# Packed constants, two load queues, earlier table stores, and a full-array spread with one-byte indices in a graph network on one core

## The chip, the core and the metric

The kernel runs on one core of a Trainium2 chip. Its time is the device time of one execution in microseconds; 1929.51 us is the median of three (1928.19, 1929.51 and 1930.03). A core has TensorE (PE; its weight loads are PEld in the profile), VectorE (DVE), ScalarE (ACT), GpSimd (POOL) and SyncE (SP), each with a program of its own, that wait for one another by semaphores. SP does no arithmetic: it issues DMAs. ACT and POOL can issue DMAs too, in order with their other work.

## The reference

There are 3125 nodes with 32 features, and 100,000 edges with 16 features, sorted by their target. Two layers follow each other. Both gather a node row for each edge, make a message from it, sum the messages by node, add the result to x and normalise.

```
# layer 0
edge_mats = (edge_attr_16 @ kernel + bias).reshape(e, 32, 32)
neighbors = x[dst]
transformed = einsum('eij,ej->ei', edge_mats, neighbors)
x = layernorm(x + segment_sum(transformed, src, n))
# layer 1
feat = concatenate([x[src], edge_attr_16], axis=1)
m = relu(feat @ W1.T + b1)
z = segment_sum(m, dst, n) / maximum(count, 1)     # mean by target
x = layernorm(x + relu(z @ W2.T + b2))
```

## The kernel before

Five parts run one behind the other, each a block in which every engine has its program: the preparation (the first `nc.Block`, L251 to L402), `message_stage` (layer 0's messages), `source_stage` (their sum by source), `hidden_stage` and `target_stage` (layer 1). All engines meet at the end of each block.

**Preparation.** The indices come in twice: as rows (100 partitions of 1000 edges, `rows_i`) and as columns (125 partitions, `col_i`). DVE makes from them, one step at a time (`step` waits for each instruction), the lowest target of every 125 edges (`piece_low`), the ids of which half of the nodes each index is in (`half_f`, `pick_16`) and the target less the lowest target of its piece (`near_16`, L373). These go to tables in DRAM (`row_table`, `half_table`), as do the first rows of every piece (`piece_first`). PE multiplies all of x with the layer's kernel in 25 tiles (L312), for which x stands transposed in four groups of 32 partitions (`x_cols_sb`, four equal DMAs, after POOL has cleared the tile); ACT copies the products out of PSUM (L322) and stores them as `edge_table`: for every node 17 rows (16 bond features and the bias) of 32 numbers. The bond features of the first 8000 edges are split in a high and a low part (`early_high` by ACT, `early_low` by POOL) for matmuls in the fp32r format, and stored to `bond_parts_dram`.

SP issues nearly every DMA of the block in the order in which L254 to L287 have them: target rows, x and kernel, early bonds, source rows, `starts`, columns; then, once DVE has given `tiles_known`, five small stores; when these have landed, five small loads; x itself in two pieces (L273, L274); 28 constants (`consts`, L276), many of them small and some stored into several groups of partitions; then the early bonds' parts (L278), `row_table` (L281 to L283) and `half_table` (L287). The constants that are matmul operands are rounded by ACT (L335), for which it waits for all of them.

**Layer 0.** `message_stage` takes 1000 edges at a time, a super; there are 100. As the edges are sorted, 125 edges (a piece) touch few nodes, and if every piece has targets within a span of `CLOSE_NODES` the close variant runs (it does for these inputs). Of each piece the 256 rows of `edge_table` from its first target on are loaded (`table_rows`, 8 pieces, half of them issued by SP and half by ACT, L790). In two chunks c of 128 rows:

- `spread` (PE, L880): the 32 parts of the bond features and a row of ones are spread over 128 rows. 500 edges stand in partitions 0 to 32 and the other 500 in 64 to 96; two matmuls of 33 rows each take them, into two PSUM banks.
- `product` (DVE, L825): a row is kept where its node is the edge's (`near == close_node`) and is zero elsewhere.
- `turn` (PE, L889): 16 matmuls of 125 edges, each into one of four groups of 32 columns, multiply the products with the table rows and sum over both chunks.

`send` (PE, L898) turns the result by two transposes, between copies of ACT (L842, L847). PE's order in one super s is: spread(s, 0), turn(s-1, 0), spread(s, 1), send(s-2), turn(s-1, 1). SP loads `bonds` (two DMAs) and `near` (one, broadcast over 128 partitions) for two supers at a time (L798 to L806), after waiting until the slot is free (L802); there are four slots. Behind the first 8 supers the bond features are split on the way: for every four supers POOL loads a chunk (L934), ACT rounds it (L856, in its program behind the table loads of the second super of four), POOL subtracts (L939) and issues two stores (L943), and it waits for their landing before it loads the next.

## Time and profile before

| | us |
|---|---|
| median of three runs (lowest, highest) | 1929.51 (1928.19, 1930.03) |
| the profiled execution | 1931.87 |
| its span, first to last instruction | 1930.3 |
| PE busy in the span | 1736.0 |
| DVE busy | 1407.5 |
| ACT busy | 1111.9 |
| POOL busy | 611.2 |

The page of the profile gives sums and shares of one execution. A busy share is a mean over stages with different limits, so the rows further down are by stage. In the timeline a row is a run of like instructions on one engine: its start, how long it took from the first start to the last end, their count, and in brackets the idle time ahead of it with what ended it. Matmuls overlap and their ends are modelled, so that the distance from start to start tells more than the length. Rows that end in q belong to an engine's queue of issues.

### The profile page before, as it was taken

Reading aid. Unit: us, or ns where it says so; the run is one execution under the profiler, and the core shown is the slowest. Engines: PE = TensorE matmul, PEld = TensorE weight load, DVE = VectorE, ACT = ScalarE, POOL = GpSimd, SP = SyncE. Lnnn points to the kernel's source line nnn. Section 1 sums busy time; section 2 is a strip of 40 time slices with the busy share of each in tenths; the row PEclk is TensorE's granted clock in tenths of the full one; section 3 lists DMA queues with packets and bytes.
Section 4 is the critical chain, followed back from the end, with each engine's and each line's share of the span. In section 5 each row is a group of like instructions: output and inputs, shape, how many; then the busy total and the mean of one; then the engine's idle time right before and its main releaser. Section 6 shows DMA issues by size and latency. Waiting matters only on the chain. (4 is left out here: it accounts for less than half of the span.)

```text
span 1930.3 us, 39962 instructions
## 1 busy us (share of the span) xinstructions
PE 1736.0 (90%) x11550; PEld 1347.2 (70%) x11551; DVE 1407.5 (73%) x1644; ACT 1111.9 (58%) x1632; POOL 611.2 (32%) x513
## 2 busy tenths in 40 slices
PE   4099999999799999999999959999999999999674
PEld 3055555555599999999999946666666666666564
DVE  3156666666699999999999656777777767766784
ACT  4022222221399999999999725665666666665561
POOL 1011111111000000000000058888888888887000
PEclk9999999999999999999999969999999999999655
DMA  8588888888100000000000034444444434443000
GB/s 213 143 207 202 200 203 205 204 204 202 40 1 0 0 0 0 0 0 0 0 0 0 1 80 91 98 100 90 96 95 92 99 92 98 92 93 73 1 0 9
DMA packets 201681, 160.48 MB, mean 83 GB/s; under 512 B 156483, under 2 KB 179637, under 8 KB 201518
## 3 DMA queue, kind: packets, MB, share of 16 engines
q1 hardware_dynamic: 113838, 112.19, 22.6%
q0 software_dynamic: 26928, 27.77, 7.8%
q10 hardware_dynamic: 60880, 20.10, 4.7%
q8 instruction: 16, 0.26, 0.1%
q14 instruction: 19, 0.16, 0.0%
HBM read 137.27 MB, written 22.19 MB: 83 GB/s over the span
## 5 line engine op out<-in xcount | busy, mean ns | idle before, releaser
L1136 PE MATMUL src_sums_ps<-src_place,src_masked 125*128 125x400 f32 x3200 | 582.6, 344 | 5.7 <-DVE src_place L1097 5.7
L1136 PEld LDWEIGHTS src_sums_ps<-src_place,src_masked 125*128 125x128 f32 x3200 | 582.2, 188 | 6.5 <-DVE src_masked L1090 6.4
L1380 POOL DMA_INDIRECT node_rows_m<-hidden_table,src_id_m x400 | 524.8, 1312 | 122.1 <-issue 117.2
L1401 DVE TENSOR_SCALAR pick_m<-index_m,node_id 128x1000 fp32r<-128x1000 int16 x550 | 422.9, 820 | 188.7 <-PE gather_ps_m L1532 176.8
L1532 PE MATMUL gather_ps_m<-pick_m,pair_parts 128*128 128x500 f32 x1300 | 395.5, 420 | 9.6 <-DVE pick_m L1401 9.6
L825 DVE SCALAR_TENSOR_TENSOR product_m<-near_m,close_node,spread_ps_m 128x1000 f32<-128x1000 int16 x200 | 250.9, 1255 | 180.4 <-PE spread_ps_m L880 178.6
L1058 ACT ACTIVATE src_place<-node_iota,src_quarter_col 125x800 fp32r<-125x800 int16 x300 | 287.7, 959 | 52.9 <-PE src_sums_ps L1136 52.2
L1097 DVE TENSOR_SCALAR src_place<-node_iota,src_quarter_col 125x800 fp32r<-125x800 int16 x500 | 298.7, 631 | 10.6 <-PE src_sums_ps L1136 3.3
L1532 PEld LDWEIGHTS gather_ps_m<-pick_m,pair_parts 128*128 128x128 f32 x1300 | 226.9, 193 | 100.1 <-issue 41.9
L1064 ACT ACTIVATE src_place<-src_place 125x800 fp32r<-125x800 f32 x300 | 247.5, 857 | 0.0
L1090 DVE TENSOR_TENSOR src_masked<-src_parts,src_quarter_mask 125x2048 fp32r<-125x2048 f32 x100 | 228.4, 2284 | 0.1
L880 PE MATMUL spread_ps_m<-bonds_m,spread_close_sb 33*128 33x500 f32 x400 | 156.7, 781 | 54.6 <-DMA bonds_m<-bond_parts_dram 53.2
L1205 POOL MEMSET src_w_blocks<- 128x192 f32 x1 | 0.3, 263 | 632.7 <-POOLq L1047 632.7
L1423 ACT ACTIVATE hidden_m<-hidden_ps_m,b_sb 48x500 f32<-48x500 f32 x200 | 134.2, 671 | 84.9 <-PE hidden_ps_m L1494 45.6
L847 ACT ACTIVATE messages<-spread_ps_m 125x256 f32 (+1 forms) x100 | 38.4, 384 | 229.8 <-PE spread_ps_m L898 210.0
L880 PEld LDWEIGHTS spread_ps_m<-bonds_m,spread_close_sb 33*128 33x128 f32 x400 | 57.2, 284 | 129.3 <-issue 93.2
L1503 PE MATMUL hidden_ps_m<-identity_sb,node_rows_m 125*48 125x125 f32 x800 | 108.2, 279 | 39.2 <-DMA node_rows_m<-hidden_table,src_id_m 39.1
L1503 PEld LDWEIGHTS hidden_ps_m<-identity_sb,node_rows_m 125*48 125x48 f32 x800 | 82.2, 125 | 77.5 <-DMA node_rows_m<-hidden_table,src_id_m 54.6
L1413 ACT ACTIVATE pick_m<-index_m,node_id 128x1000 fp32r<-128x1000 int16 x100 | 112.3, 1123 | 11.6 <-DMA index_m<-row_table 8.3
L1427 ACT ACTIVATE turned_m<-turned_ps_m 128x250 f32<-128x250 f32 x100 | 38.1, 381 | 129.2 <-PE turned_ps_m L1470 129.2
L889 PE MATMUL turned_ps_m<-product_m,table_rows_m 128*32 128x125 f32 x1600 | 106.2, 415 | 0.6 <-DMA table_rows_m<-edge_table 0.6
L889 PE MATMUL send_ps_m<-product_m,table_rows_m 128*32 128x125 f32 x1600 | 106.0, 415 | 0.0
(145 smaller groups left out, 1501.4 us busy)
## 6 DMA issues: line engine op xcount, KB each, us to landing
near_m<-row_table SPq DMA_DIRECT2D x50, 500.0 KB, 5.0
table_rows_m<-edge_table ACTq DMA_DIRECT2D x400, 32.0 KB, 3.4
table_rows_m<-edge_table SPq DMA_DIRECT2D x400, 32.0 KB, 3.5
bonds_m<-bond_parts_dram SPq DMA_DIRECT2D x100, 125.0 KB, 3.3
index_m<-row_table SPq DMA_DIRECT2D x50, 250.0 KB
bond_m<-bond_parts_dram SPq DMA_DIRECT2D x100, 125.0 KB
bond_m<-bond_parts_dram SPq DMA_DIRECT2D x200, 62.5 KB
mask_m<-half_table SPq DMA_DIRECT2D x100, 125.0 KB
```

What stands on the lines that cost most here:

```text
L825: nc.vector.scalar_tensor_tensor(out=by_group(product[:, slot % 2, c, :]), in0=by_group(near[:, slot, :]), scalar=close_node[:, c:c + 1], ...
L880: last = nc.tensor.matmul(spread_ps[:, SUPER_GROUPS * c + k, 0:GROUP], spread_close_sb[rows, c, :], bonds[rows, slot // 2, slot % 2, :], s ...
L889: last = nc.tensor.matmul(to[w * D:(w + 1) * D, j * PIECE:(j + 1) * PIECE], table_rows[:, slot, q, c, :], product[:, slot % 2, c, q * PIEC ...
L1058: nc.scalar.activation(place[:, t, :], node_iota[:, 0:QUARTER_NODES], ACT.Abs, bias=src_quarter_col[:, bass.ds(s * BATCH + t, 1)], scale=- ...
L1064: nc.scalar.activation(made, made, ACT.Relu, bias=1.0, scale=-1.0).then_inc(act_placed, 1)
L1090: nc.vector.tensor_tensor(masked[:, slot % SLOTS, :, :, :], parts[:, slot % 2, :, :].unsqueeze(2).to_broadcast(shape), quarter_mask[:, bas ...
L1097: nc.vector.tensor_scalar(place[:, t, :], node_iota[:, 0:QUARTER_NODES], src_quarter_col[:, bass.ds(s * BATCH + t, 1)], None, ALU.is_equal ...
L1136: last = nc.tensor.matmul(sums_ps[:, a, b, 0:HALF_QUARTER], masked[:, slot, t, 2 * a:2 * a + 2, :].rearrange("p q c -> p (q c)"), place[:, ...
L1380: pool.indirect_dma_start(node_rows[:, slot, t, :], None, hidden_table, bass.IndirectOffsetOnAxis(src_id[:, at:at + 1], 0)).then_inc(rows_ ...
L1401: nc.vector.tensor_scalar(pick[:, pick_slot(h), :], index[:, slot, :], node_id[:, h:h + 1], None, ALU.is_equal).then_inc(pick_ready, 1)
L1503: last = nc.tensor.matmul(hidden_ps[0:HID, k, t * EDGE_TILE:(t + 1) * EDGE_TILE], node_rows[:, slot, k * GROUP_TILES + t, :], identity_sb[ ...
L1532: last = nc.tensor.matmul(gather_ps[:, slot * SUPER_GROUPS + k, 0:GROUP], pair_parts[:, h, :, :, :].rearrange("p a s d -> p (a s d)"), pic ...
```

## The change

Six things are done.

1. The constants come packed from the host. `consts` (128 rows of 465 numbers: kernel, bias, W2, b2, sum matrices, identity, ids, b1) and `shapes` (128 rows of 992 numbers: the operands that ACT rounds) take one DMA each, zeros included, and the single tiles are views of them. POOL clears less.
2. x arrives laid out in 7 tiles of 128 partitions (`x_tiles`), and the kernel four times over (`node_kernel`): one DMA each for four. ACT's queue issues these two and the early bonds at its start; SP's has the rows, columns and the packed constants.
3. On SP the table stores stand right behind the small loads, ahead of the early bonds' parts and of x; `node_iota` and x come later, `half_table` last.
4. The spread uses the full array: `bonds` has the 32 parts in partitions 0 to 31, ones in partition 32 and zeros in 33 to 127, for all 1000 edges of a super in one row, and the two matmuls of a chunk have 128 rows each and run into the same two banks.
5. POOL clears all of `bonds` and then sets its row of ones, one behind the other, and SP waits for both ahead of its first bonds. One DMA of 32 partitions replaces the two of `bonds`.
6. The near indices have one byte: `near_8` in the preparation, `near_table` in DRAM and `near` in layer 0 are uint8 for int16.

```diff
@@ tiles of the preparation
-        x_cols_sb = sb(ctx, "x_cols_sb", [128, NODES], F32)
+        x_tiles_sb = sb(ctx, "x_tiles_sb", [128, -(-NODE_TILES // EDGE_PS), NODE_TILE], F32)
-        near_16 = sb(ctx, "near_16", [PREP, PER * GROUP], I16)
+        near_8 = sb(ctx, "near_8", [PREP, PER * GROUP], U8)
...
@@ SP in the preparation
                 sp.dma_start(rows_i[:, 0, :], by_prep(dst_rows)).then_inc(rows_loaded, 16)
-                sp.wait_ge(cols_cleared, 1)
-                for g in range(EDGE_PS):
-                    sp.dma_start(x_cols_sb[g * D:(g + 1) * D, 0:N], x_cols).then_inc(kernel_loaded, 16)
-                    sp.dma_start(node_kernel_sb[g * D:(g + 1) * D, :], node_kernel).then_inc(kernel_loaded, 16)
-                sp.dma_start(early_whole[:, :], by_segment(bond_rows[:, 0:EARLY])).then_inc(early_loaded, 16)
                 sp.dma_start(rows_i[:, 1, :], by_prep(src_rows)).then_inc(rows_loaded, 16)
                 sp.dma_start(starts[:, :], span_starts.partition_broadcast(PREP)).then_inc(rows_loaded, 16)
                 sp.dma_start(col_i[:, 0, :], src_cols).then_inc(cols_loaded, 16)
                 sp.dma_start(col_i[:, 1, :], dst_cols).then_inc(cols_loaded, 16)
+                sp.dma_start(shapes_sb[:, :], shapes).then_inc(consts_loaded, 16)
+                sp.dma_start(consts_sb[:, :], consts).then_inc(consts_loaded, 16)
...
+                sp.wait_ge(rows_ready, 1)
+                sp.dma_start(by_prep(near_table[0, :]), near_8[:, :]).then_inc(rows_stored, 16)
+                sp.dma_start(by_prep(row_table[ROWS_DST, :]), pick_16[:, 0, :]).then_inc(rows_stored, 16)
+                sp.dma_start(by_prep(row_table[ROWS_SRC, :]), pick_16[:, 1, :]).then_inc(rows_stored, 16)
+                sp.wait_ge(early_split, 2)
+                sp.dma_start(by_segment(bond_parts_dram[0:BOND, 0:EARLY]), early_high[:, :].bitcast(F32)).then_inc(early_stored, 16)
+                sp.dma_start(by_segment(bond_parts_dram[BOND:, 0:EARLY]), early_low[:, :].bitcast(F32)).then_inc(early_stored, 16)
+                sp.dma_start(node_iota[:, :], node_row.partition_broadcast(EDGE_TILE)).then_inc(nodes_loaded, 16)
                 sp.wait_ge(cleared, 1)
                 sp.dma_start(node_feats[:, 0:FULL, :], ...
                 sp.dma_start(node_feats[0:TAIL, FULL, :], ...
-                for to, of in consts:
-                    sp.dma_start(to, of).then_inc(consts_loaded, 16)
...
                 sp.wait_ge(halves_ready, 2)
...
@@ ACT in the preparation
+                act.dma_start(node_kernel_sb[:, :], node_kernel).then_inc(kernel_loaded, 16)
+                act.dma_start(x_tiles_sb[:, :, :], x_tiles).then_inc(kernel_loaded, 16)
+                act.dma_start(early_whole[:, :], by_segment(bond_rows[:, 0:EARLY])).then_inc(early_loaded, 16)
                 act.wait_ge(early_loaded, 16)
...
-                act.wait_ge(consts_loaded, 16 * len(consts))
+                act.wait_ge(cleared, 1)
+                act.wait_ge(consts_loaded, 32)
...
@@ layer 0
-        near = sb(ctx, name("near"), [128, TABLE_SLOTS, SUPER], I16)
+        near = sb(ctx, name("near"), [128, TABLE_SLOTS, SUPER], U8)
-        bonds = sb(ctx, name("bonds"), [128, PAIR_SLOTS, 2, GROUP], F32R)
+        bonds = sb(ctx, name("bonds"), [128, PAIR_SLOTS, 2, SUPER], F32R)
...
+                if first_use(s):
+                    sp.wait_ge(ones_set, 2)
                 if not early(s, TABLE_SLOTS):
                     sp.wait_ge(product_done, s * CLOSE_CHUNKS - (TABLE_SLOTS - 2) * CLOSE_CHUNKS)
                     sp.sem_inc(slot_free, 1)
-                parts = bond_parts_dram[:, bass.ds(start, 2 * SUPER)].rearrange("b (s k e) -> b k s e", s=2, k=SUPER_GROUPS)
-                for k in range(SUPER_GROUPS):
-                    sp.dma_start(bonds[k * HALF_ROWS:k * HALF_ROWS + SPLIT * BOND, pair, :, :].bitcast(F32), parts[:, k, :, :]).then_inc(bond_loaded[pair], 16)
+                sp.dma_start(bonds[0:SPLIT * BOND, pair, :, :].rearrange("b s e -> b (s e)").bitcast(F32), bond_parts_dram[:, bass.ds(start, 2 * SUPER)]).then_inc(bond_loaded[pair], 16)
...
                 for k in range(SUPER_GROUPS):
-                    rows = slice(k * HALF_ROWS, k * HALF_ROWS + BOND_ROWS)
-                    last = nc.tensor.matmul(spread_ps[:, SUPER_GROUPS * c + k, 0:GROUP], spread_close_sb[rows, c, :], bonds[rows, slot // 2, slot % 2, :],
-                                            start=True, stop=True)
+                    last = nc.tensor.matmul(spread_ps[:, SUPER_GROUPS * c + k, 0:GROUP], spread_close_sb[:, c, :],
+                                            bonds[:, slot // 2, slot % 2, k * GROUP:(k + 1) * GROUP], start=True, stop=True)
...
-            pe.wait_ge(ones_set, SUPER_GROUPS)
+            pe.wait_ge(ones_set, 2)
...
-            for k in range(SUPER_GROUPS):
-                at = k * HALF_ROWS + SPLIT * BOND
-                nc.gpsimd.memset(bonds[at:at + 1, :, :, :].bitcast(F32), 1.0).then_inc(ones_set, 1)
+            nc.gpsimd.memset(bonds[:, :, :, :].bitcast(F32), 0.0).then_inc(ones_set, 1)
+            pool.wait_ge(ones_set, 1)
+            nc.gpsimd.memset(bonds[SPLIT * BOND:SPLIT * BOND + 1, :, :, :].bitcast(F32), 1.0).then_inc(ones_set, 1)
```

## Rows read from the trace of the kernel before

**Rows 1.** Windows: us, busy time per engine (instructions), granted clock, DMA share, GB/s.

```profile
0.00:86.40 86.40, 20.36 (x100) 16.55 (x101) 22.32 (x43) 21.66 (x35) 7.15 (x16) 1.00 0.67 176
...
91.10:508.90 417.80, 413.31 (x3800) 225.11 (x3800) 250.91 (x200) 88.60 (x223) 69.97 (x91) 1.00 0.81 195
508.90:1930.30 1421.40, 1302.35 (x7650) 1105.57 (x7650) 1134.28 (x1401) 1001.62 (x1375) 529.88 (x404) 0.93 0.20 44
```

**Rows 2.** Timeline of the preparation: start us, us, engine (q: queue), line, operation.

```profile
21.18 2.58 DVE L352 CAST rows_f<-rows_i 100x2000 f32<-100x2000 int32 x1 [21.18 <-DMA starts<-span_starts]
...
41.93 1.85 ACT L331 ACTIVATE halves<-half_f 100x2000 bf16<-100x2000 f32 x1
...
45.37 6.57 SPq L274 DMA_DIRECT2D node_feats<-x  x1
51.98 0.85 SPq L276 DMA_DIRECT2D close_node<-close_col  x1
...
67.62 0.78 SPq L276 DMA_DIRECT2D spread_bond_f<-spread_bond  x2
...
76.20 4.70 SPq L287 DMA_DIRECT2D half_table<-halves  x4
86.36 3.57 POOL L928 MEMSET bonds_m<- 1x2000 f32 x2 [63.65 <-issue]
```

**Rows 3.** Timeline of PE alone, one super of layer 0.

```profile
309.78 0.79 PE L880 MATMUL spread_ps_m<-bonds_m,spread_close_sb 33*128 33x500 f32 x2
310.49 1.06 PE L889 MATMUL turned_ps_m<-product_m,table_rows_m 128*32 128x125 f32 x16
311.49 0.79 PE L880 MATMUL spread_ps_m<-bonds_m,spread_close_sb 33*128 33x500 f32 x2
312.20 0.79 PE L898 MATMUL spread_ps_m<-identity_sb,turned_m 128*125 128x128 f32 x2
312.92 1.06 PE L889 MATMUL turned_ps_m<-product_m,table_rows_m 128*32 128x125 f32 x16
313.91 0.79 PE L880 MATMUL spread_ps_m<-bonds_m,spread_close_sb 33*128 33x500 f32 x2
```

**Rows 4.** Windows of L1136 alone, 400-column matmuls: PE busy (count), PEld, clock.

```profile
520.00:525.00 5.00, 5.00 (x17) 4.95 (x16) 1.00 0.00 0
526.00:531.00 5.00, 5.00 (x29) 5.00 (x29) 1.00 0.00 0
```

**Rows 5.** Timeline of PE alone in the hidden stage, first place.

```profile
1253.31 1.20 PE L1532 MATMUL gather_ps_m<-pick_m,pair_parts 128*128 128x500 f32 x2
1254.44 1.06 PE L1470 MATMUL turned_ps_m<-hidden_m,w_sb 128*32 128x250 f32 x8
```

**Rows 6.** Windows, all engines: the granted clock is third from the end.

```profile
1252.40:1255.60 3.20, 3.20 (x16) 1.42 (x14) 0.74 (x1) 0.03 (x1) 2.59 (x3) 0.50 0.12 16
```

**Rows 7.** Timeline of PE alone in the hidden stage, second place.

```profile
1406.28 0.71 PE L1532 MATMUL gather_ps_m<-pick_m,pair_parts 128*128 128x500 f32 x2
1406.92 0.63 PE L1470 MATMUL turned_ps_m<-hidden_m,w_sb 128*32 128x250 f32 x8
1407.48 1.17 PE L1532 MATMUL gather_ps_m<-pick_m,pair_parts 128*128 128x500 f32 x4
```

**Rows 8.** Waits of SP's queue, 110 to 510 us: total, times, longest.

```profile
SPq L802 <- DVE product_m L825: 26.2, 31, 1.2
```

**Rows 9.** Timeline of all engines from 300 to 318 us, layer 0.

```profile
300.17 0.62 ACT L856 ACTIVATE chunk_high_m<-chunk_whole_m 128x500 fp32r<-128x500 f32 x1 [2.28 <-issue]
...
310.99 0.60 POOL L934 DMA_DIRECT2D chunk_whole_m<-bond_rows  x1 [6.97 <-issue]
...
313.92 0.91 SPq L805 DMA_DIRECT2D bonds_m<-bond_parts_dram  x2
...
316.73 0.62 ACT L856 ACTIVATE chunk_high_m<-chunk_whole_m 128x500 fp32r<-128x500 f32 x1 [2.30 <-issue]
```

**Rows 10.** DMA issues, 110 to 510 us: count, KB each, median us to landing.

```profile
chunk_whole_m<-bond_rows POOLq DMA_DIRECT2D x22, 250.0 KB, 4.5
```

More of the change, by code:

```diff
@@ L1777, in laid_out, with full @@
     sum_parts[PARTS * D, D] = 1
+    groups = 128 // D
+    x_tiles = np.zeros((-(-nodes // (groups * NODE_TILE)) * groups * NODE_TILE, D), np.float32)
+    x_tiles[:x.shape[0]] = x
+    x_tiles = x_tiles.reshape(-1, groups, NODE_TILE, D).transpose(1, 3, 0, 2).reshape(groups * D, -1, NODE_TILE)
+    def full(block, at=0):
+        rows = np.zeros((128, block.reshape(block.shape[0], -1).shape[1]), np.float32)
+        rows[at:at + block.shape[0]] = block.reshape(block.shape[0], -1)
+        return rows
```

105 lines of the change are left out of this document (43 added, 62 removed).

## The prediction

> **What bounds the kernel now.** I read the busy time by stage first [rows 1]. The span of 1930.3 us falls into the preparation (0 to 86.4 us), a start-up of 4.7 us, layer 0's loop over 100 supers of 1000 edges (91.1 to 508.9), and the later stages (508.9 to 1930.3). The change touches the code of the first three, so the 1421.4 us of the last are carried over.
>
> In the preparation no engine is busy: PE 20, DVE 22, ACT 22 of 86.4 us [rows 1]. SP's queue sets the end [rows 2]: it issues in program order, it stalls 6.57 us on the small piece of x at 45.37, it spends 51.98 to 68.40 on the constants, and only then stores the tables, the last (halves) at 76.20 to 80.90. Yet DVE had its first input only at 21.18, and ACT had the halves ready at 43.78.
>
> In the loop PE is busy 413.3 of 417.8 us, DVE 251, ACT 89, POOL 70 [rows 1]: PE is the bound. One super takes 313.91 - 309.78 = 4.13 us of PE [rows 3]: first spread pair 0.71, turn 0.99, second spread pair 0.72, send 0.72, turn 0.99.
>
> Now the clock, where the page misleads. The column of the granted clock says 1.00 through the preparation and layer 0 [rows 1], but the matmuls say otherwise. In the source stage it says 1.00 too, while 17 matmuls of 400 columns start or run in 5.00 us at 520 to 525 and 29 at 526 to 531 [rows 4]: about 0.33 and 0.18 us each, thus 1.2 and 2.4 GHz. The record evidently begins with the first change, near 525, and what lies ahead of it is shown as full. Layer 0's own forms agree with the low level: one column at 1.2 GHz is 0.83 ns, and a 500-column pass is 0.417 us. In the hidden stage a full-array pair of 500 columns ahead of a column-tiled phase takes 1254.44 - 1253.31 = 1.13 us where the clock is 0.50, and 1406.92 - 1406.28 = 0.64 where it is full [rows 5 to 7]. Layer 0's pair (two half-array matmuls side by side) takes 0.71 = 0.417 + 0.29 of loading and draining: the low level. So all 417.8 us run at 1.2 GHz.
>
> **The change part by part, layer 0.** (a) The spread pair becomes two full-array matmuls one after the other. At the low clock the first pair costs 1.13 for 0.71, +0.42 [rows 3, 5]. The second pair is followed by the send, which is full-array too, so one change of tiling goes. No row of before shows this junction at the low clock; pair and send cost between 1.13 + 0.72 = 1.85 (nothing saved) and two passes of 0.417, two of 0.213 and one load and drain of 0.29 = 1.55. I take 1.55, as the full-array matmuls of the hidden stage follow each other without a gap. Low-clock super: 1.13 + 0.99 + 1.55 + 0.99 = 4.66 us (bound 4.96).
> (b) At the high clock: first pair 0.64, a turn 0.56 (eight matmuls of 250 columns in four column tiles have the columns of our sixteen of 125: 1407.48 - 1406.92) [rows 7], second pair and send 0.85 (passes of 0.42 and 0.21, one load and drain of 0.64 - 0.42 = 0.22), turn 0.56: 2.61 us. PE would no longer be the bound.
> (c) Which level will it be? Ahead of the rise at 525 PE ran full-array matmuls back to back [rows 4]. In layer 0 it never ran dry and still stayed low; there the array streams for 0.417 x 2 + 0.833 x 2 + 0.427 = 2.93 of 4.13 us, with 33 of each 64 rows in use in the spread, and drains between five tilings. After the change it streams 0.417 x 4 + 0.833 x 2 + 0.427 = 3.76 of 4.66 us at the low level, with all rows addressed. In the hidden stage the clock came back from 0.50 with such a mixture of full-array and column-tiled phases (eight column-tiled between two runs of full-array at 1253 to 1256) [rows 5, 6]. I expect the rise early in the loop, and that it holds.
> (d) What is late next, at the high clock. DVE: two products of 250.91/200 = 1.25 us [rows 1], 2.51 a super; the one-byte index leaves the count of elements. SP: it waited 26.2 of 400 us at its wait for a free pair (31 times) [rows 8], so it works some 3.86 us a super; one bonds issue in each pair of supers goes (two span 0.91 us, so one about 0.52 with its register work) [rows 9], leaving 3.60. The bond chunks: each four supers, ACT's split at 300.17 leads over POOL's subtraction and the two stores' landing to the next load at 310.99, 10.82 us, and that load lands in 4.5 [rows 9, 10]: 15.3 us a chunk, 3.83 a super, now hidden under the 16.56 between two splits. Most of it are DMA landings; the near broadcast falls from 500 KB to 250 a pair, so they may shorten (0.3 to 0.8 us a chunk); I keep 15.3. So the loop goes at about 3.83 a super, 0.30 less: 22 chunk intervals give 22 x (16.56 - 15.3) = 28, the ten supers behind the last chunk at SP's 3.6 or so give 4: -32. Bounds: 3.6 a super throughout (-53), and 4.03 if the landings lengthen (-10).
> (e) The start: POOL clears 128x4000 and then sets the row of ones. The two memsets of 1x2000 took 3.57 [rows 2], both on one row and so 0.88 ns an element whatever the partitions; now 3.5 + 3.5 = 7.0, and SP waits for both ahead of the first bonds, with near and its table rows queued behind. Before, bonds went out at once and the first spread stood at 91.1, 4.7 us into the block. Now 7.1 plus 3.9 for issue and landing: +6.3 (bounds +3 and +8).
>
> **Preparation.** Loads go out from 1 us on both queues, and x in 0.46 MB where four copies had 1.56. Rows come first: DVE starts when both and the starts have landed, at about 10 for 21.18 (3.5 MB of loads at the 195 GB/s of the loop's row, half of it ahead; bounds 8 and 15). ACT's edge copies wait for the early bonds, which were ninth in SP's order and are third in ACT's now: some 6 us earlier, and the halves follow at 38 for 43.8. On SP the constants' 16.4 us shrink to two issues under the loads, beside DVE's work; the table stores (6.3 us of issue) go ahead, under the edge stores. What is left is DMA time: 0.67 x 86.4 = 58 us of all sixteen engines [rows 1], less some 5 for the copies of x. So it can't end before about 54, and if SP's 6.57 stall recurs and the halves (4.7 issue, 4 landing) come last, near 58. I take 58: -28 (bounds 50 and 70: -36 and -16). That the stores compete with the edge stores is in this.
>
> Sum: 1930.3 - 28 + 6 - 32 = 1876 of span. The profiled run took 1931.9, 2.4 over the median of 1929.5; so the median becomes about 1876 (1929.5 - 54 = 1875.5).
>
> **Rivals.** A, the forecast: the clock rises and holds, 1876, own range 1846 to 1908: preparation -36 to -16, start +3 to +8, loop -53 to -10, not all at one end.
> B: it rises and falls back again and again, since PE at 2.61 of 3.83 us now waits for a third of the time. For: nothing in layer 0 of before had such waits while the clock was up, so no row shows that it holds there. Against: the later stages, where PE waits at times too, have 0.93 as their mean clock [rows 1]. A half at 4.66 and half at 3.83 gives 4.2 a super, but low stretches are partly hidden by the four slots: about 4.1, -3, so 1905. The Trainium skill, "TensorE: Matmul & The Clock Gate", Part 1, says that idle gaps between bursts bring the low rate back; by that this rival would be it, if the gaps of a loop of 3.83 us are long enough, which no row here shows.
> C, the slower one: the clock never rises. Place: layer 0's spread; price: 4.66 - 4.13 = 0.53 a super (up to 0.83), +53 to +83 on 100; with -22 from the rest 1960 to 1990. It decides from about 60 of 100 supers at the low clock (0.53 x 60 = 32 against 0.3 x 40 + 22). For: 410 us of busy PE have not raised it. Against: (c). The Trainium skill speaks for it and against the change: "TensorEngine Tiling (Array Packing)", Performance Considerations, has contractions of up to 64 rows run two at a time in row tiles; by that alone giving the tiling up is a loss, and the time is this rival's, 1960 or more. The trace agrees as far as the pair goes: 0.71 side by side, 1.13 in turn at the same clock.
> D: the preparation saves nothing, as DMA holds it (edge stores, then tables), with the loop as in A: 1904.
>
> **How the numbers follow.** Chances: A 0.70, B 0.10, C 0.15, D 0.05. Likeliest 1876. The range of 1846 to 1930 holds nearly all of A, B and D, and leaves C out: some 8 in 10. About 0.2% (4 us) is what a measurement of this kernel can tell. Faster 0.80, same 0.04, slower 0.16.
>
> **What would show it.** The clock's first record, or the spacing of the full-array pair in the loop (0.64 for 1.13), shows A or C. PE's waits for bonds and products, and POOL's chunk loads 15.3 us apart, show (d); if they stand 14.4 apart, SP is the bound. DVE's first step at 10, the block's end at 58 and the first spread at 69 show the rest. Wrong would be: a low clock in the loop, a chunk interval above 16, or a preparation that ends behind 70.

## The result, and the profile after

| | before | after |
|---|---|---|
| median, us (lowest, highest) | 1929.77 (1928.19, 1931.46) | 1904.59 (1898.33, 1906.12) |
| ratio to before | | 0.9862 (0.985 to 0.9875) |
| span of the profiled execution | 1930.3 | 1903.0 |
| preparation, to the first clearing of `bonds` | 86.4 | 67.9 |
| from there to the first spread | 4.8 | 10.6 |
| layer 0's loop, to the last send | 417.4 | 405.5 |
| the rest | 1421.8 | 1418.9 |

The kernel became faster by 25 us (1.4%) where 54 (2.8%) were forecast. The time lies inside the range. One of the four executions of the kernel called "queues spread" below was in a slow state (5085 us) and is left out of its figures. The ends of the parts are read from the first `bonds` clearing, the first spread and the last transpose in each timeline. Windows of after over nearly the same stretches, columns as in [rows 1]:

```profile
0.00:67.87 67.87, 20.31 (x100) 16.50 (x101) 22.01 (x43) 21.54 (x35) 3.53 (x9) 1.00 0.70 210
67.87:78.48 10.61, 0.00 (x0) 0.03 (x1) 0.00 (x0) 0.00 (x0) 7.60 (x3) 1.00 0.41 92
78.48:483.00 404.52, 319.78 (x3798) 195.18 (x3798) 247.53 (x200) 77.53 (x221) 69.88 (x91) 0.85 0.80 170
483.00:1903.00 1420.00, 1297.34 (x7656) 1103.62 (x7652) 1142.97 (x1401) 1000.11 (x1376) 529.58 (x404) 0.93 0.20 44
```

In the loop PE is busy 320 of 404.5 us, where it was 413 of 418 [rows 1]. It got faster and then had to wait: the granted clock is 0.85 on the mean, and this time the record covers the loop, since its first entry stands at 86.6, 8 us behind the first spread. The loop nevertheless became only 12 us shorter.

The timeline of the preparation after, against [rows 2]:

```profile
13.44 1.20 DVE L341 CAST rows_f<-rows_i 100x2000 f32<-100x2000 int32 x1 [13.44 <-DMA starts<-span_starts]
...
33.24 0.29 SPq L261 DMA_DIRECT2D near_table<-near  x1
...
38.85 1.85 ACT L319 ACTIVATE halves<-half_f 100x2000 bf16<-100x2000 f32 x1
39.80 19.93 SPq L270 DMA_DIRECT2D node_feats<-x  x1
...
59.78 3.56 SPq L274 DMA_DIRECT2D half_table<-halves  x4
67.87 3.43 POOL L912 MEMSET bonds_m<- 128x4000 f32 x1 [48.21 <-issue]
71.36 3.42 POOL L914 MEMSET bonds_m<- 1x4000 f32 x1
...
74.81 0.33 SPq L792 DMA_DIRECT2D bonds_m<-bond_parts_dram  x1
...
78.48 2.01 PE L866 MATMUL spread_ps_m<-bonds_m,spread_close_sb 128*128 128x500 f32 x4 [42.56 <-DMA bonds_m<-bond_parts_dram]
```

DVE starts 8 us earlier and the tables are stored at 33, but SP then spends 19.93 us on issuing the small piece of x, and the halves, ready at 40.7, go out at 59.78. The two clearings take 6.9 us, and the first spread stands behind them.

PE alone, one super at the high clock (compare [rows 3]; L866 is the spread, L875 the turn and L884 the send, whatever tile name the trace gives their output):

```profile
470.40 0.72 PE L866 MATMUL spread_ps_m<-bonds_m,spread_close_sb 128*128 128x500 f32 x2
471.05 0.64 PE L875 MATMUL send_ps_m<-product_m,table_rows_m 128*32 128x125 f32 x16
471.62 0.72 PE L866 MATMUL spread_ps_m<-bonds_m,spread_close_sb 128*128 128x500 f32 x2
472.18 0.38 PE L884 MATMUL spread_ps_m<-consts_sb,turned_m 128*125 128x128 f32 x2
472.49 0.64 PE L875 MATMUL send_ps_m<-product_m,table_rows_m 128*32 128x125 f32 x16
473.05 0.71 PE L866 MATMUL spread_ps_m<-bonds_m,spread_close_sb 128*128 128x500 f32 x2
```

A super takes 473.05 - 470.40 = 2.65 us of PE, against 4.13. What holds it up are the waits of after from 100 to 480 us (engine, line, what it waited for: total, times, longest):

```profile
ACT chunk_high_m L843 <- DMA chunk_whole_m<-bond_rows: 126.9, 22, 7.3
...
PE spread_ps_m L884 <- ACT turned_m L829: 78.5, 25, 5.3
```

ACT stands in front of every one of the 22 chunks until it has landed, for at least 4.0 us and at most 7.3. So no step of the ring waits for PE, and the ring runs at its own pace. Behind that wait in ACT's program are the copies (L829) that PE's send needs. In this timeline of all engines of after the chain is seen at one chunk (compare [rows 9]):

```profile
290.64 0.62 ACT L843 ACTIVATE chunk_high_m<-chunk_whole_m 128x500 fp32r<-128x500 f32 x1 [7.33 <-DMA chunk_whole_m<-bond_rows]
...
291.85 0.79 PE L884 MATMUL spread_ps_m<-consts_sb,turned_m 128*125 128x128 f32 x2 [5.35 <-ACT turned_m L829]
...
300.36 0.60 POOL L920 DMA_DIRECT2D chunk_whole_m<-bond_rows  x1 [5.89 <-issue]
...
305.67 0.62 ACT L843 ACTIVATE chunk_high_m<-chunk_whole_m 128x500 fp32r<-128x500 f32 x1 [4.00 <-DMA chunk_whole_m<-bond_rows]
```

Between the third and the last but one of the 23 chunks the loads stand 16.59 us apart on the mean, where they stood 16.52 apart before. The ring (load, landing, ACT, POOL, stores, their landing, the next load) thus paces the loop at the same interval that PE had set before. It is not the interval that I worked out: the median landing of the chunk went from 4.5 [rows 10] to 5.8 us. DMA issues of after, 100 to 480 us:

```profile
near_m<-near_table SPq DMA_DIRECT2D x46, 250.0 KB, 4.1
chunk_whole_m<-bond_rows POOLq DMA_DIRECT2D x22, 250.0 KB, 5.8
```

The loop's gain is at its end. From the issue of the last chunk's load to the last send it took 34.5 us, where it had taken 49.2, so 14.7 less, while the part ahead of it took 2.8 more. The last supers have no ring ahead of them, and PE goes through them faster than before.

### The profile page after: what moved, and what is told of

Its sections match the earlier page's. It is cut to its first block and busy times, and to the rows that moved or that the text cites. A ratio compares the mean times of both kernels' runs of the same rounds, so it can differ in the third digit from the quotient of the medians.

```text
span 1903.0 us, 39792 instructions
## 1 busy us (share of the span) xinstructions
PE 1637.4 (86%) x11550; PEld 1315.3 (69%) x11551; DVE 1412.5 (74%) x1644; ACT 1099.2 (58%) x1632; POOL 610.6 (32%) x507
## 5 line engine op out<-in xcount | busy, mean ns | idle before, releaser
L1387 DVE TENSOR_SCALAR pick_m<-index_m,consts_sb 128x1000 fp32r<-128x1000 int16 x550 | 431.7, 836 | 177.4 <-PE gather_ps_m L1518 165.0
L812 DVE SCALAR_TENSOR_TENSOR product_m<-near_m,consts_sb,spread_ps_m 128x1000 f32<-128x1000 uint8 x200 | 247.5, 1255 | 190.6 <-PE spread_ps_m L866 153.0
L866 PE MATMUL spread_ps_m<-bonds_m,spread_close_sb 128*128 128x500 f32 x400 | 163.1, 493 | 48.0 <-DMA bonds_m<-bond_parts_dram 45.2
L1409 ACT ACTIVATE hidden_m<-hidden_ps_m,consts_sb 48x500 f32<-48x500 f32 x200 | 134.0, 670 | 82.0 <-PE hidden_ps_m L1480 45.6
L1489 PE MATMUL hidden_ps_m<-consts_sb,node_rows_m 125*48 125x125 f32 x800 | 107.4, 278 | 43.5 <-DMA node_rows_m<-hidden_table,src_id_m 43.5
L1489 PEld LDWEIGHTS hidden_ps_m<-consts_sb,node_rows_m 125*48 125x48 f32 x800 | 81.8, 124 | 81.7 <-DMA node_rows_m<-hidden_table,src_id_m 61.4
L866 PEld LDWEIGHTS spread_ps_m<-bonds_m,spread_close_sb 128*128 128x128 f32 x400 | 68.8, 215 | 95.5 <-issue 93.6
L1399 ACT ACTIVATE pick_m<-index_m,consts_sb 128x1000 fp32r<-128x1000 int16 x100 | 112.2, 1122 | 11.0 <-DMA index_m<-row_table 7.7
L884 PE MATMUL spread_ps_m<-consts_sb,turned_m 128*125 128x128 f32 x200 | 49.1, 333 | 79.8 <-ACT turned_m L829 79.5
L884 PEld LDWEIGHTS spread_ps_m<-consts_sb,turned_m 128*125 128x125 f32 x200 | 41.2, 223 | 100.2 <-ACT turned_m L829 93.8
```

The source lines that it names most:

```text
L812: nc.vector.scalar_tensor_tensor(out=by_group(product[:, slot % 2, c, :]), in0=by_group(near[:, slot, :]), scalar=close_node[:, c:c + 1], ...
L866: last = nc.tensor.matmul(spread_ps[:, SUPER_GROUPS * c + k, 0:GROUP], spread_close_sb[:, c, :], bonds[:, slot // 2, slot % 2, k * GROUP:( ...
L1387: nc.vector.tensor_scalar(pick[:, pick_slot(h), :], index[:, slot, :], node_id[:, h:h + 1], None, ALU.is_equal).then_inc(pick_ready, 1)
L1409: nc.scalar.activation(hidden[0:HID, k, :], hidden_ps[0:HID, k, 0:GROUP], ACT.Relu, bias=b1_sb[:, 0:1]).then_inc(relu_done, 1)
L1489: last = nc.tensor.matmul(hidden_ps[0:HID, k, t * EDGE_TILE:(t + 1) * EDGE_TILE], node_rows[:, slot, k * GROUP_TILES + t, :], identity_sb[ ...
```

## The experiments

The numbers by part, read from the profiled execution of each kernel in the same way as in the first table (us); the medians are those of all its timed runs, and the last column is the mean from the third chunk load to the last but one:

| kernel | median | preparation | start | loop | chunk loads apart |
|---|---|---|---|---|---|
| before | 1929.8 | 86.4 | 4.8 | 417.4 | 16.5 |
| after | 1904.6 | 67.9 | 10.6 | 405.5 | 16.6 |
| after, run again | 1900.9 | 70.4 | 10.6 | 398.0 | 16.3 |
| early chunk load | 1877.5 | 69.5 | 10.7 | 379.1 | 15.3 |
| old spread | 1911.5 | 69.1 | 3.6 | 418.1 | 16.5 |
| old spread and early load | 1911.9 | 70.0 | 3.6 | 417.8 | 16.5 |
| two-byte near | 1910.1 | 67.8 | 10.6 | 410.1 | 16.8 |
| spread from 33 rows | 2001.6 | 69.5 | 10.6 | 498.7 | 19.8 |
| x by GpSimd | 1898.0 | 69.7 | 10.7 | 397.8 | 16.2 |
| x behind the halves | 1900.6 | 68.4 | 10.6 | 400.4 | 16.4 |
| queues spread | 1895.8 | 66.6 | 10.7 | 401.0 | 16.5 |
| early load, x by GpSimd, clearing by pairs | 1873.5 | 70.0 | 7.2 | 374.7 | 15.2 |
| early load, queues, clearing by pairs | 1869.8 | 66.4 | 7.3 | 381.0 | 15.6 |
| early load, table loads 3 and 5 | 1981.0 | 71.0 | 10.3 | 479.4 | 19.4 |

My theory is that the clock's rise took PE off the bound, that the ring of chunks took its place, and that in the preparation SP's queue was the limit. The rivals: the gain of the loop comes from the smaller near transfer, not from the clock; and in the preparation the transfers themselves are the limit.

**The chunk's load earlier.** POOL issues the load of the next chunk right behind the stores of this one, ahead of the wait for their landing.

```diff
+                if more:
+                    load(i + 1)
...
-            with pool.Fori(1, BOND_CHUNKS) as i:
-                load(i)
+            with pool.Fori(1, BOND_CHUNKS - 1) as i:
                 split(i)
+            split(BOND_CHUNKS - 1, False)
```

> The changed kernel with one step moved: POOL issues the load of the next bond chunk right behind the two stores of this one, ahead of its wait for their landing. Theory 1 (the loop of layer 0 is held by the ring load, split, store, landing, load: 16.6 us for four supers in the changed kernel, with ACT waiting for the load in every chunk): ACT's wait for the chunk load (126.9 us between 100 and 480 us) all but goes, SP's issues become the bound at about 3.6 us a super, the loop falls from 404 to about 365 us, the kernel from 1905 to about 1865. The dips of the clock become fewer, as PE no longer waits 5 us in each chunk. Theory 2 (the loop is held by the transfers themselves, with 0.80 of the DMA time taken): the waits move to the table rows or bonds and the time stays within 8 us of 1905.

Measured: 1877.5 us (1872.9 to 1887.26), 0.9733 (0.9693 to 0.9773) of before. Waits from 100 to 440 us, and the chunk's landing among the DMA issues:

```profile
ACT chunk_high_m L843 <- DMA chunk_whole_m<-bond_rows: 14.1, 6, 3.2
...
PE spread_ps_m L866 <- DMA bonds_m<-bond_parts_dram: 60.5, 18, 6.1
...
chunk_whole_m<-bond_rows POOLq DMA_DIRECT2D x21, 250.0 KB, 7.8
```

The wait for the chunk falls from 126.9 us to 14.1, though its landing takes 7.8 us now, and the loop goes from 405.5 (398.0 in the other run) to 379.1. So the ring was what bounded the changed loop. The next wait in line takes part of it back: PE now waits 60.5 us for bonds. They land in 5.0 us where they took 3.5, and SP, which waits only 15.6 us in those 340, has little time left to issue them earlier. The chunk's longer landing comes with its place behind the two stores in POOL's queue: it is 7.6 us with the old spread and the early load too.

**The old spread.** The changed kernel, with the spread of the kernel before (and its bonds tile, two DMAs a pair and two short memsets); preparation and one-byte near stay.

```diff
-                                            bonds[:, slot // 2, slot % 2, k * GROUP:(k + 1) * GROUP], start=True, stop=True)
+                    rows = slice(k * HALF_ROWS, k * HALF_ROWS + BOND_ROWS)
+                    last = nc.tensor.matmul(spread_ps[:, SUPER_GROUPS * c + k, 0:GROUP], spread_close_sb[rows, c, :],
+                                            bonds[rows, slot // 2, slot % 2, :], start=True, stop=True)
```

> The changed kernel with the spread of before: bonds in two half arrays of 33 rows, two DMAs, a row of ones each, no clearing; the one-byte indices and the preparation stay. Theory 1 (the gain of layer 0 came from the clock, which the full-array spread raised): no rise of the clock in the loop, 4.13 us a super, loop near 417 us, start-up 5 us, so 1903 + 13 - 6 = 1910 us. Theory 2 (the loop's time is set by the chunk ring and the clock is beside the point): the loop stays at 404 us, and the kernel gets 6 us faster than the changed one, near 1898.

Measured: 1911.5 us (1909.43 to 1913.73), 0.9901 (0.9877 to 0.9925). The window of its loop, from the first spread to the last send:

```profile
72.73:490.87 418.14, 413.29 (x3800) 225.08 (x3800) 251.19 (x200) 86.53 (x222) 70.79 (x92) 1.00 0.71 165
```

It is the loop of before to within a microsecond (PE 413.29 busy), although the DMA share fell from 0.81 to 0.71 with the smaller near. The 1.00 is again the stretch ahead of the clock's first record, which stands at 507.5 here, behind the loop. So the smaller transfer alone gives nothing, and without the full-array spread and its clock the loop gains nothing. The chunk's load lands in 4.4 us here (100 to 480 us), as before (4.5), and in 5.8 in the changed kernel: it is the new spread, not the smaller near, that comes with the longer landing.

**Old spread with the early load.** Both edits above.

> Two changes at once: the spread of the kernel before (two half-array matmuls side by side per chunk, one-byte near indices kept), and each bond chunk's load issued right behind the stores of the chunk before. The first alone gave 1911.5, the second alone, on the full-array spread, 1877.5. Theory 1 (at the low clock TensorE's 4.13 us for a super of edges are the bound, and the ring of chunks is hidden below it at 16.5 us for 4 supers; only the high clock uncovers the ring): the early load brings nothing here, 1909 to 1912, loop 417 us. Rival (the ring paces the loop in both, and the low clock costs something else): the loop falls to 390 or less and the time to 1885 or less.

Measured: 1911.9 us (1910.65 to 1913.78), loop 417.8. The early load is worth 19 to 26 us of loop at the high clock and nothing at the low one: PE's 4.13 us a super hide the ring there. The two edits depend on one another, and the change had only the first.

**Two-byte near indices.** `near_table`, `near_8` and `near` in int16 again.

> The changed kernel with two-byte near indices (500 KB for 250 a pair of supers). Theory 1 (the ring is made of DMA landings, which grow with the traffic beside them): the chunk load and the stores land later by some 0.5 us in sum, 17.1 us a chunk, +12 us, near 1917. Theory 2 (the landings grew because SP's and ACT's transfers now come in bursts behind each chunk, whatever their size): within 4 us of the changed kernel, 1905.

Measured: 1910.1 us (1908.67 to 1912.67), 0.9896 (0.9872 to 0.9919). The two ratios of the changed kernel are 0.9862 and 0.9845, so the byte is worth 0.34 to 0.51%, some 7 to 10 us, with the full-array spread; the intervals of the first and of this one just meet. So the gain is small beside the scatter. Near lands in 6.0 us, for 4.1 and 5.2 in the two runs of the changed kernel. The ring takes 16.8 us a chunk, for 16.6 and 16.3, and the time lies between the two theories. So near's bytes lengthen the ring a little, but the chunk's load lands in 5.9, for 5.8 and 5.5: twice the bytes don't move it as the step from before did. In these runs the byte pays only where the ring is uncovered.

**The spread from 33 rows.** The full-array spread in turn, but its matmuls take rows 0 to 32 alone, in which all that is not zero stands. Columns, order and clearing are unchanged.

```diff
-spread_close_sb[:, c, :], bonds[:, slot // 2, slot % 2, k * GROUP:(k + 1) * GROUP]
+spread_close_sb[0:SPLIT * BOND + 1, c, :], bonds[0:SPLIT * BOND + 1, slot // 2, slot % 2, k * GROUP:(k + 1) * GROUP]
```

> The changed kernel, but the two spread matmuls of a chunk take only the 33 rows in use (they still follow each other in one half of the array; the clearing stays). It tells what raised the clock. Theory 1 (the rows that a matmul addresses): the clock stays at 1.2 GHz through the loop, 4.7 us a super or more, 1970 us. Theory 2 (that PE streams for longer, since the pair runs in turn): the clock rises as in the changed kernel and the time stays near 1905.

Measured, in a single run: 2001.6 us. PE alone, one super:

```profile
301.55 1.20 PE L866 MATMUL spread_ps_m<-bonds_m,spread_close_sb 33*128 33x500 f32 x2
...
303.67 1.20 PE L866 MATMUL spread_ps_m<-bonds_m,spread_close_sb 33*128 33x500 f32 x2
304.80 0.79 PE L884 MATMUL spread_ps_m<-consts_sb,turned_m 128*125 128x128 f32 x2
...
306.51 0.79 PE L866 MATMUL spread_ps_m<-bonds_m,spread_close_sb 33*128 33x500 f32 x1
```

4.96 us a super, PE busy 495.34 of 498.27 us, and the clock's first record only at 595.1. The same columns stream through the array as in the changed kernel, which had its rise after 8 us; only the rows differ. 4.96 is the upper bound that I gave for rival C: the second spread and the send are 1.13 and 0.72 here, with nothing saved between them; this send shows another form (128*125) than the spread ahead of it (33*128). The 97 us between this kernel and the changed one are the rise and the saving at this junction together; at the forecast's 4.66 us a super for all rows at the low clock, an estimate, some 30 of them would be the junction (4.96 for 4.66).

**x by GpSimd.** The two loads of x leave SP's queue and go out behind POOL's clearings.

> The changed kernel, with the two loads of x into node_feats issued by GpSimd right behind its four clearings, rather than by SP behind node_iota. In the changed kernel SP spent 19.93 us on the second of them (39.80 to 59.73) and issued the four half tables only then, though ScalarE had had them since 40.7; the block ended at 67.87. Theory 1 (the stall of SP's queue set the block's end): the half tables go out at about 41 to 44 and their writes end the block at 55 to 58; the time falls by 10 to 13 us, to about 1893. Theory 2 (the transfers themselves are the limit: edge table stores, broadcasts and x fill the 16 engines until then, and the stall only shows it): the block ends at 65 or later and the time stays within 3 us of 1904.6.

Measured: 1898.0 us (1890.75 to 1901.17), 0.9818 (0.9793 to 0.9843). Timeline:

```profile
42.65 7.63 SPq L272 DMA_DIRECT2D half_table<-halves  x4
69.65 3.44 POOL L914 MEMSET bonds_m<- 128x4000 f32 x1 [48.09 <-issue]
```

The halves go out 17 us earlier and the block ends no earlier (69.65, for 67.87 and 70.36 in the two runs of the changed kernel). Theory 1 falls: the 19.93 us of issuing that looked like the limit were not. **x behind the halves** asks the same with another order:

> The changed kernel, with the two loads of x on SP still, but behind the four half tables rather than ahead of them. The half tables go out from 40.7, when ScalarE has made them, then x. Theory 1 (a stall of the queue behind x, of some 20 us wherever x stands): x is issued at about 44 and 48, the stall runs to about 67, and the block ends at 66 to 70: no gain, 1904. Theory 2 (the stall lasts until the edge table's stores, issued by 37, have landed at about 60, whatever stands there): the stall ends at about 60 and the block at about 62; the time falls by 5 to 6 us, to about 1899.

Measured: 1900.6 us (1896.11 to 1903.98), 0.9839 (0.9814 to 0.9863); the halves at 41.25, the small piece of x took 11.59 us of issuing at 51.39, the block ended at 68.4. Neither order matters. The loop (397.8 and 400.4) seemed better than that of the changed kernel, in which nothing of it had been touched. That asked for a control, **the changed kernel again**:

> The changed kernel itself again, so that the others of this call stand beside it on the same chip: 1898 to 1906 as before, block end 67.9, loop 398 to 406. In the last call kernels that altered only the preparation had loops of 397.8 and 400.4 us against 405.5; if the scatter of the landings between chips or runs explains that, this one falls anywhere in 397 to 406 too.

Measured: 1900.9 us (1899.51 to 1902.18), 0.9845 (0.9828 to 0.9861), block end 70.36, loop 398.0. So the loop of one and the same kernel differs by 7.5 us between the two profiles, with a ring that hangs on landings (16.6 and 16.3 us a chunk), and the block's end by 2.5. The two kernels before have shown no gain over that.

**Queues spread.** On the same chip as the control: x and node_iota by GpSimd behind its subtraction, the halves by ScalarE behind its last conversions.

```diff
-                sp.dma_start(node_iota[:, :], node_row.partition_broadcast(EDGE_TILE)).then_inc(nodes_loaded, 16)
+                pool.dma_start(node_iota[:, :], node_row.partition_broadcast(EDGE_TILE)).then_inc(nodes_loaded, 16)
...
-                        sp.dma_start(by_prep(half_table[side, half, :]), halves[:, side, half, :]).then_inc(rows_stored, 16)
+                        act.dma_start(by_prep(half_table[side, half, :]), halves[:, side, half, :]).then_inc(halves_stored, 16)
```

> The changed kernel, with what stands last in SP's queue of the preparation spread over the queues: the two loads of x and node_iota issued by GpSimd behind its subtraction (at about 22), the four half tables issued by ScalarE behind its last conversions (at about 44). Moving x alone left the block's end at 69.65 although SP then issued the half tables at 42.65, and SP's queue went on moving about 110 GB/s until 67.8. Theory 1 (the drain of SP's one queue sets the block's end: 3.4 MB of near, pick, early bonds, iota, x and halves are issued behind 33 and leave it at some 110 GB/s, while ScalarE's queue is empty from 58): SP keeps 1.5 MB, the halves follow the last edge store, the block ends at 57 to 61 and the time falls by 7 to 10 us against the changed kernel in this call. Theory 2 (the bytes of all queues together are the limit): the block ends at 66 or later, the time within 3 us.

Measured: 1895.8 us (1893.02 to 1898.07), 0.9811 (0.9791 to 0.983), block end 66.60. Windows of this kernel:

```profile
36.00:48.00 12.00, 0.53 (x2) 0.00 (x0) 3.24 (x9) 5.65 (x9) 0.00 (x0) 1.00 1.05 393
48.00:60.00 12.00, 0.00 (x0) 0.00 (x0) 0.32 (x2) 0.00 (x0) 0.00 (x0) 1.00 0.59 209
60.00:66.60 6.60, 0.00 (x0) 0.00 (x0) 0.00 (x0) 0.00 (x0) 0.00 (x0) 1.00 0.08 26
```

and of the changed kernel:

```profile
20.00:48.00 28.00, 15.92 (x78) 13.14 (x71) 15.83 (x30) 17.15 (x28) 0.00 (x0) 1.00 0.98 298
48.00:60.00 12.00, 0.00 (x0) 0.00 (x0) 0.00 (x0) 0.00 (x0) 0.00 (x0) 1.00 0.41 140
60.00:67.87 7.87, 0.00 (x0) 0.00 (x0) 0.00 (x0) 0.00 (x0) 0.00 (x0) 1.00 0.37 111
```

The end comes 3.8 us earlier than in the control beside it and 1.3 earlier than in the first run, the time is 5 us shorter, with intervals that just meet, and theory 1 wanted 57 to 61 for the end. The truth lies between the two: from 20 to 48 us the sixteen engines are full (0.98), so no order of issues can help there; behind 48 they are at 0.4 with all that is left issued or behind SP's stall, and spreading the queues raises this to 0.59 only. At its end the share of this kernel is 0.08, and from 62 to 64 us it is 0.06, which is the work of one engine out of sixteen. So the block waits at last for transfers that keep one or two engines busy. The trace doesn't tell the sixteen apart, and no run spread these transfers otherwise, so that a few engines have a backlog through the whole tail is likely but not shown.

**Three edits together.** The early load, x by GpSimd and the clearing of bonds by pairs of slots:

```diff
-                if first_use(s):
-                    sp.wait_ge(ones_set, 2)
+                if early(s, TABLE_SLOTS):
+                    sp.wait_ge(ones_set, 2 * pair + 2)
...
+            for pair in range(PAIR_SLOTS):
+                if pair:
+                    pool.wait_ge(ones_set, 2 * pair)
+                nc.gpsimd.memset(bonds[:, pair, :, :].bitcast(F32), 0.0).then_inc(ones_set, 1)
+                pool.wait_ge(ones_set, 2 * pair + 1)
+                nc.gpsimd.memset(bonds[SPLIT * BOND:SPLIT * BOND + 1, pair, :, :].bitcast(F32), 1.0).then_inc(ones_set, 1)
```

> Three edits on the changed kernel: the early chunk load (1877.5 alone), x issued by GpSimd (as in the run on that alone), and the clearing of bonds split by pair of slots (zero and ones of pair 0 first, 128x2000 and 1x2000, then those of pair 1), so that the first bonds load waits for 1.76 + 1.76 us of clearing by the rate of the 128x4000 one (3.43 us) rather than for 3.43 + 3.42. If the three add up: 1877.5 less 10 to 13 for x less 3.4 for the clearing, about 1863, and the stretch from the block's end to the first spread falls from 10.6 to 7.2 us. If the transfers are the limit of the preparation, 1874 remains.

Measured: 1873.5 us (1870.44 to 1878.45), 0.9708 (0.9684 to 0.9732). Windows:

```profile
69.96:77.17 7.21, 0.00 (x0) 0.03 (x1) 0.00 (x0) 0.00 (x0) 7.04 (x4) 1.00 0.47 110
77.17:451.84 374.67, 301.96 (x3800) 185.38 (x3800) 247.62 (x200) 80.23 (x222) 70.80 (x93) 0.90 0.89 184
```

The clearing gives its 3.4 us exactly (7.21 for 10.6), x nothing. With the spread queues in place of x alone:

> The edits of the run before this one (queues of the preparation), with the early chunk load and the clearing by pairs. Those two with x issued by GpSimd gave 1873.5, with a block end at 69.96. If the drain of SP's queue is what set that end: 1873.5 less 9 to 12, about 1863, with block end 57 to 61, 7.2 us to the first spread and a loop of 372 to 379. If not: 1873.

Measured: 1869.8 us (1867.15 to 1876.07), 0.9679 (0.9663 to 0.9695), block end 66.4. The block's end is again 5 us or more late, and the loop 381.0 rather than at most 379, so it stays above 1863. It is the fastest of all, 61.5 us below before (1931.4 beside it), where the changed kernel on the same chip is 30.4 below.

**What bounds the early load's loop?** SP had almost no waits left, so one table load was moved from SP to ScalarE.

```diff
-SYNC_PIECES, SCALAR_PIECES = range(PIECES // 2), range(PIECES // 2, PIECES)
+SYNC_PIECES, SCALAR_PIECES = range(PIECES // 2 - 1), range(PIECES // 2 - 1, PIECES)
```

> The kernel with the early chunk load (1877.5, loop 379.1 us, 3.79 us for a super of edges), with SP issuing seven of a super's sixteen table loads and ScalarE nine, rather than eight each. With the chunk's ring out of the way, SP waited only 15.6 of 340 us, and all else of its time is issuing (8 x 0.365 us and half of 0.36 + 0.35 for bonds and near indices, and what stands between them). Theory 1 (SP's issuing is what bounds the loop then): 0.37 us less for each super, loop 345 to 360, time 1845 to 1860, unless ScalarE's nine loads and copies become the bound near 3.8 to 4.2. Theory 2 (the transfers are, at a DMA share of 0.9): no change, loop 376 to 382, time within 4 us of 1877. If ScalarE is as near to its limit as SP, the time rises by 5 to 40 us.

The expectation has its counts wrong: a super has eight table loads, not sixteen, so this run puts three on SP and five on ScalarE. Measured: 1981.0 us (1979.14 to 1983.98), 1.0264 (1.0247 to 1.0281). PE's largest wait, 100 to 440 us, then the loads of the row numbers into the registers of ScalarE and SP (line, shortest/median/longest ns, 200 to 400 us):

```profile
PE spread_ps_m L884 <- ACT turned_m L829: 97.2, 49, 4.6
...
L773 ACTq TENSOR_LOAD <-piece_first x41: 1108/1131/4171, 202.0 to 396.2; - x41
...
L773 SPq TENSOR_LOAD <-piece_first x41: 665/672/3518, 204.5 to 398.7; - x41
```

and the same in the kernel with four and four:

```profile
L773 ACTq TENSOR_LOAD <-piece_first x52: 305/309/1321, 200.4 to 393.2; - x52
...
L773 SPq TENSOR_LOAD <-piece_first x52: 294/300/1277, 200.4 to 397.7; - x52
```

A super takes 4.79 us for 3.79 (340 us over 71 and 89.7 of them). ScalarE's program gets a fifth issue, some 0.5 us (five take 2.53 or 2.35 us), and its register load takes 1131 ns for five numbers where four took 309; on SP three take 672 where four took 300. That is 1.3 us more for ScalarE, of whose time 86 of 340 us were waits before (64.7 for the send, 14.1 for chunks, 7.2 for the turn), about 0.96 a super. That would leave 0.4 of the 1.0 to be seen in the time; the other 0.6 isn't resolved by these rows. ScalarE waits for nothing that the trace names now, so its program is the bound, and PE waits 97 us for it. Both theories miss: SP's issuing was not all, and ScalarE was nearer to its limit than I had thought. Whether SP's issuing, ScalarE's program or the transfers (share 0.91) hold the loop at 3.79 stays open.

## Why the prediction was right and wrong

Right in sign, in the rise of the clock and in what bounds the loop behind it. Two terms had the wrong size, and the clock did not hold. The sum of the forecast (-28, +6.3, -32) came as -18.5, +5.8 and -12, with -3 in the rest that I had carried over unchanged.

**The clock, (a) to (c).** Right in the rise, wrong in that it would hold: 22 times it fell again (under rival B). The clock had been at its low level in layer 0 and rose 8 us into the loop. PE's super at the high level measures 2.65 us, forecast 2.61. At the low level the first pair takes 1.13 and the second with the send 1.56 (327.05 to 328.61), forecast 1.13 and 1.55. PE alone in after:

```profile
323.22 0.79 PE L884 MATMUL spread_ps_m<-consts_sb,turned_m 128*125 128x128 f32 x2 [3.52 <-ACT turned_m L829]
...
324.93 1.20 PE L866 MATMUL spread_ps_m<-bonds_m,spread_close_sb 128*128 128x500 f32 x2
326.06 1.06 PE L875 MATMUL send_ps_m<-product_m,table_rows_m 128*32 128x125 f32 x16
327.05 1.20 PE L866 MATMUL spread_ps_m<-bonds_m,spread_close_sb 128*128 128x500 f32 x2
...
328.61 0.77 PE L875 MATMUL send_ps_m<-product_m,table_rows_m 128*32 128x125 f32 x16
```

Of my two reasons in (c), rows addressed and time in which the array streams, the 33-row run keeps the second and takes away the first, and the rise is gone. So the second was not enough by itself. Whether the first is, no run shows.

**Rival C** fell: no low clock throughout. The Trainium skill, "TensorEngine Tiling (Array Packing)", Performance Considerations, would keep contractions of up to 64 rows in row tiles. The runs agree that in turn costs more at one clock (4.96 for 4.13 us a super with 33 rows), and differ in the outcome: with all 128 rows the clock rises and a super is 2.65.

**Rival B** gave the right number, 1905, by luck, with a part of the mechanism. The clock did fall back: 22 low stretches in layer 0, 123 of 405 us, about one for each chunk. Windows of after that follow the clock's record, columns as in [rows 6]:

```profile
298.30:308.40 10.10, 8.46 (x118) 5.37 (x116) 7.39 (x6) 2.19 (x6) 1.94 (x3) 1.00 0.79 157
308.50:311.80 3.30, 3.30 (x30) 2.15 (x32) 1.98 (x2) 0.65 (x2) 1.03 (x2) 0.50 0.80 173
311.90:322.10 10.20, 7.80 (x108) 4.31 (x100) 7.84 (x7) 1.41 (x5) 0.60 (x1) 1.00 0.82 184
322.20:328.90 6.70, 5.68 (x48) 3.63 (x52) 1.87 (x2) 1.62 (x5) 2.45 (x3) 0.50 0.80 168
```

PE waited 3.52 us ahead of 323.22, and the low stretch begins at 322.1. But the falls did not make the time: the low stretches are PE catching up behind a wait, while ACT and POOL's ring runs on at its own pace, since ACT waits for the load at each chunk, and PE still waits 78.5 of 380 us for ACT. The early load, with 89 of 379 us still low, took 19 to 26 us off the loop. B wanted 4.1 us a super from the clock; the 4.05 measured come from the ring. The Trainium skill, "TensorE: Matmul & The Clock Gate", Part 1, says that idle gaps bring the low rate back; the trace agrees: each of the 22 falls stands in or behind a wait of PE of 1.4 to 5.4 us. By the runs the low rate follows the wait here and is not the cost.

**(d), the failed step of the loop.** I let the ring run at 15.3 us a chunk, out of landings taken from before, and said that they might even shorten. It ran at 16.6 (16.3 in the other run). The chunk's landing went from 4.5 to 5.8 us (5.5); the rest of the ring, from ACT's split to the next load, took 10.6 on the mean, near my 10.8. A reason that would fit: before, the loop went steadily; after, PE rushes through its supers behind each chunk, and SP and ACT issue their table, bonds and near loads in a burst into which the chunk's load falls. The mean DMA share (0.80 for 0.81) hides it. The bound of (d), 4.03 a super with longer landings and -10 for the loop, was the case that came, at 4.05 and -12; I had its price and took the other end. My bounds were also counted from 413 us, 100 supers of PE's 4.13, while the loop had taken 417.8: from there 4.03 a super is -15, and 3.6 is -58. That the ring is the cause is shown by the early load. That the landing lengthened with the new spread is shown too (4.4 with the old one and the same near). That it is the bursts is only suggested: the new spread also loads bonds by one DMA of 250 KB for two of 125, and no run took the bursts away.

**Preparation, the second failed step.** Block end 58 forecast, 67.9 and 70.4 measured (-18.5 and -16). DVE started at 13.4 (forecast 10, bounds 8 and 15), early bonds 3 us earlier rather than 6. The floor of 54 was worked out as the transfers' time spread evenly over sixteen full engines; measured are 0.70 x 67.87 = 47.5 us of it, less than my 53, but the engines are full only from 20 to 48. In the first 20 us their share is 0.61, which loses some 8 us, and behind 48 it is 0.4, which loses some 12. I saw the stall at x coming (6.57 there, 19.93 here) and put its cost at 4 us, and with it out of the way nothing is won: the term that was missing is time in which the transfers don't fill the engines, most of it the tail. D, in which the transfers take all of the gain, points at the same side and goes too far: two thirds of the 28 came. That its 1904 is the measured time is luck, as it has the loop at -32.

**(e), the start.** Right: 6.85 us of clearing (forecast 7.0), +5.8 for +6.3. The same forecast rate gave the 3.4 us of the split clearing.

**What would be wrong,** I had written, was a low clock in the loop, a chunk interval above 16, or a preparation that ends behind 70. The interval of 16.6 was the sign that counted. The clock was low in part, and the preparation ended at 67.9 and, run again, at 70.4.

## What to carry to other kernels

When an engine is made faster, take the next bound with landings at the new pace, not at the old one: a ring of load, work, store and load again has no slack in it that a mean DMA share shows, and its first repair is to issue the next load ahead of the wait for the stores (19 to 26 us here, and nothing while PE was the bound). A matmul with few rows in use can be worth running with all rows, zeros included, if it brings the clock up: measure the spacing of a known pair, since the record of the clock shows 1.00 until its first change. A long row of issuing on a queue is not proof that the queue is the limit: move it once, and look at the DMA share by windows.

## What the runs showed of the hardware

- Two matmuls of 500 columns over 33 rows in turn, in the same mixture, never brought the clock up in 498 us (a single run); over 128 rows they did within 8 us (first record 595.1 against 86.6).
- Loading row numbers from SBUF into registers took 1131 ns for five (ScalarE), 309 and 300 for four (ScalarE, SP) and 672 for three (SP), in the median: of the three, four at once took the least.
- The issue of a DMA of 6.6 KB (53 rows of x), right behind the larger piece of x, kept SP for 6.57, 11.59 or 19.93 us in three kernels. The last two of these end their preparation at 68.4 and 67.9.
- POOL's clearing takes 3.43 us for 128x4000 and 3.42 for 1x4000: here the partitions cost nothing.
- At the end of a block of many transfers (queues spread, 62 to 64 us) the DMA share was 0.06, the work of one engine out of sixteen, while the whole block waited for it.
